# First second-half edge turn moved to the end of its tick, biases split before tick 0, three node units moved to earlier ticks

### What does this kernel compute?

```python
h = relu(layernorm(x))                       # x: 50000 x 64
agg = segment_sum(relu(h[src]), dst, 50000)  # 25000 edges, dst sorted
x1 = x + relu(relu((h + agg) @ W1 + b1) @ W2 + b2)
h = relu(layernorm(x1))
Q, K, V = relu(h @ Wq + bq), h @ Wk + bk, h @ Wv + bv   # 8 heads of 8
hidden = V * hopwise[0]
for hop in range(3):   # per node, messages of its edges
    if hop == 0:
        Kj  = relu(K[src] + edge_attr)
        M   = segment_sum(norm * outer(Kj, V[src]), dst)   # 8 x 8 x 8
    else:
        M   = segment_sum(norm * M[src], dst)
    H = Q . M;  H = H / max(1, |H| / sqrt(8))
    hidden = hidden + hopwise[hop + 1] * H
out = x1 + hidden
```

### What was edited?

Three things. The first edge turn of the second half is issued as the last work of tick 54 on TensorE, and its copy as the last of that tick on ScalarE, where both stood ahead of the node work of the tick. The split of the biases into three bf16 parts is done in seven operations plus one scaling before VectorE's first tick, where sixteen stood in tick 3; its loads come first, with a semaphore of their own, and the scaling of Wv stays in tick 3. The 49 node units start at the odd ticks 1 to 91 and at ticks 34, 42 and 50; ticks 93, 95 and 97 have none. Which rows of x a unit handles still follows its number in order.

```diff
--- before.py
+++ after.py
@@ -62,7 +62,7 @@
     if (g >= E0 + CU + 2 or (g - E0) % 3 == 1) and len(F_STEP) < CU + 7:
         F_STEP[g] = len(F_STEP) - 3
 END = max(F_STEP)
-DENSE_TICKS = [2 * m + 1 for m in range(DU)]
+DENSE_TICKS = sorted([34, 42, 50] + [2 * m + 1 for m in range(DU - 3)])
 NORMS = [(0, 1), (1, 2)] + [(u, min(u + 2, CU)) for u in range(2, CU, 2)]
 NORMED = [i + 1 for i, (lo, hi) in enumerate(NORMS) for u in range(lo, hi)]
 NORMS_AT = {hi - 1: (lo, hi) for lo, hi in NORMS}
@@ -248,7 +248,7 @@
         flr, fixs, endr = (sb(n, [HALF, 4, D], F32, s_a) for n in ("end_sums", "tile_fixes", "end_rows"))
         srow, gsel = ring("src_row", [P, EH * P], 3, s_a), ring("from_here", [P, EH * P], 2, s_a)
         brow, bparts, brest = (sb(n, [3, 4 * P], F32, s_a) for n in ("bias_rows", "bias_parts", "bias_rest"))
-        bpart = sb("bias_part", [3, 4 * P], BF16, s_a)
+        bhigh, bmid, blow = (sb(n, [3, 4 * P], BF16, s_a) for n in ("bias_high", "bias_mid", "bias_low"))
         endb, delta, dprev = (sb("tile_ends", [P, 2 * TILES], F32, s_a), sb("dst_steps", [P, T + 1], F32, s_a),
                               sb("dst_before", [P, T], F32, s_a))
         s_a.close()
@@ -330,7 +330,7 @@
         varred, rooted, scaled = sem("varred"), sem("rooted"), sem("scaled")
         normed_e, normed_d = sem("normed_e"), sem("normed_d")
         v_own, a_own = sem("vec_steps"), sem("act_steps")
-        endr_in = sem("endr_in")
+        small_in = sem("bias_then_end_rows_in")
         srow_in, drow_in = sems("srow_in", 3), sems("drow_in", 3)
         g_set, searched, counted, pos_set = sem("g_set"), sem("searched"), sem("counted"), sem("pos_set")
         ends_done, ends_out, ends_back, fixes, fixes_out, fixed = (
@@ -362,7 +362,7 @@
         row_put, x_steps, x_act, x_pe, x_put = sems("row_put", 3), sem("x_steps"), sem("x_act"), sem("x_pe"), sem("x_put")
         block = ctx.enter_context(nc.Block())
 
-        N_LOADS = 14
+        N_LOADS = 11
 
         def dense_rows(t, m):
 
@@ -424,12 +424,13 @@
                     sync.dma_start(x1x[:, :, :], by_slot(d_x1)[:, 0:2, :]).then_inc(x1x_in, 16)
 
             sync.dma_start(isrc[:, :], src_tm).then_inc(src_set, 16)
-            for to, what in ((dpm[:, :], dst_pm), (dprev[1:P, :], dst_pm[0:P - 1, :]),
+            for to, what in ((hopf[:, :], hopwise.unsqueeze(0).to_broadcast([P, HOPS + 1])),
                              (brow[:, :], biases.unsqueeze(0).to_broadcast([3, 4 * P])),
-                             (hopf[:, :], hopwise.unsqueeze(0).to_broadcast([P, HOPS + 1])),
                              (ident[:, :], mats[:, 0:P])):
+                sync.dma_start(to, what).then_inc(small_in, 16)
+            load_x(0)
+            for to, what in ((dpm[:, :], dst_pm), (dprev[1:P, :], dst_pm[0:P - 1, :])):
                 sync.dma_start(to, what).then_inc(loaded, 16)
-            load_x(0)
             load_srow(0)
             for to, what in ((tmf[:, :], dst_tmf), (endb[:, :], ends.unsqueeze(0).to_broadcast([P, 2 * TILES])),
                              (spm[:, :], src_pm), (wts[:, :], weights), (colc[:, :], cols),
@@ -458,7 +459,7 @@
                     sync.wait_ge(normed_e, AU)
                     for c in range(2):
                         for k, row in enumerate((0, VE - 1)):
-                            sync.dma_start(endr[:, 2 * c + k, :], ag[row:row + 1, c * HALF:(c + 1) * HALF, :]).then_inc(endr_in, 16)
+                            sync.dma_start(endr[:, 2 * c + k, :], ag[row:row + 1, c * HALF:(c + 1) * HALF, :]).then_inc(small_in, 16)
                 if g == B0 + 4:
                     sync.wait_ge(fixes_out, 1)
                     for c in range(2):
@@ -660,7 +661,7 @@
                         ins = normalise(qe, col, EH, lambda k: h0e[e % 4][:, k, :], lambda k: xb[:, 0, k, :])
                     ins.then_inc(normed_e, 1)
                 u = g - 5 - B0
-                if 0 <= u < AU:
+                if 0 < u < AU:
                     act.wait_ge(turned_e, u + 1)
                     wait(act, mm1_e, u)
                     act.activation(hT1e[:, :], pte[:, 0:W], ACT.Copy).then_inc(copied_e, 1)
@@ -706,6 +707,9 @@
                         act.wait_ge(edge_in[e % RI], edge_rows_in(e))
                     pb, some = xp[(es[0] + 1) % RE // 2], of_pair(es[0] + 1, es)
                     act.activation(pb[:, 1, some, :], pb[:, 0, some, :], ACT.Square).then_inc(squared_e, 1)
+                if g == B0 + 5:
+                    act.wait_ge(turned_e, 1)
+                    act.activation(hT1e[:, :], pte[:, 0:W], ACT.Copy).then_inc(copied_e, 1)
 
                 u = g - C0 - 1
                 if 0 <= u < CU:
@@ -815,6 +819,27 @@
                 if done is not None:
                     ins.then_inc(done, 1)
 
+            def turn_edges(u):
+
+                e = u + AU
+                ten.wait_ge(normed_e, e + 1)
+                ten.wait_ge(s_set, u + 1)
+                if u == 0:
+                    ten.wait_ge(fixed, 64)
+                    ten.wait_ge(counted, CU)
+                wait(ten, copied_e, u)
+                for j in range(EH // 2):
+                    c = slice(j * P, (j + 1) * P)
+                    ten.matmul(pte[:, c], h0e[e % 4][:, 2 * j:2 * j + 2, :], ident[:, :], start=True, stop=False,
+                               skip_group_check=True)
+                    for k in range(2):
+                        t = 2 * j + k
+                        ins = ten.matmul(pte[k * D:(k + 1) * D, c], ag[:, u * EH + t, :],
+                                         sel[u % 2][:, t * P:(t + 1) * P], start=False, stop=(k == 1),
+                                         skip_group_check=True)
+                ins.then_inc(turned_e, 1)
+
+            ten.wait_ge(small_in, 48)
             ten.wait_ge(loaded, 16 * N_LOADS)
             for g in range(END + 1):
                 u = g - 7 - B0
@@ -829,25 +854,8 @@
                     ten.wait_ge(copied_e, u + 1)
                     wait(ten, relued_e, u)
                     ten.matmul(pae[:, 0:W], W1, hT1e[:, :], start=True, stop=True).then_inc(mm1_e, 1)
-                u = g - 5 - B0
-                if 0 <= u < AU:
-                    e = u + AU
-                    ten.wait_ge(normed_e, e + 1)
-                    ten.wait_ge(s_set, u + 1)
-                    if u == 0:
-                        ten.wait_ge(fixed, 64)
-                        ten.wait_ge(counted, CU)
-                    wait(ten, copied_e, u)
-                    for j in range(EH // 2):
-                        c = slice(j * P, (j + 1) * P)
-                        ten.matmul(pte[:, c], h0e[e % 4][:, 2 * j:2 * j + 2, :], ident[:, :], start=True, stop=False,
-                                   skip_group_check=True)
-                        for k in range(2):
-                            t = 2 * j + k
-                            ins = ten.matmul(pte[k * D:(k + 1) * D, c], ag[:, u * EH + t, :],
-                                             sel[u % 2][:, t * P:(t + 1) * P], start=False, stop=(k == 1),
-                                             skip_group_check=True)
-                    ins.then_inc(turned_e, 1)
+                if 0 < g - 5 - B0 < AU:
+                    turn_edges(g - 5 - B0)
                 for e in ENDS_AT.get(g, []):
                     ten.wait_ge(normed_e, e + 1)
                     for k in range(EH):
@@ -917,6 +925,8 @@
                     ten.wait_ge(normed_d, m + 1)
                     wait(ten, copied1_d, m)
                     turn_dense(ptd, zd[m % 2], turned1_d)
+                if g == B0 + 5:
+                    turn_edges(0)
 
                 if g == 3:
                     ten.matmul(pprep[:, 0:P], dpm[:, 0:1].to_broadcast([P, P]), ident[:, :], start=True, stop=True)
@@ -1139,16 +1149,19 @@
 
             def prep_bias():
 
-                own.add(vec.tensor_scalar(Wv, Wv, hopf[:, 0:1], None, ALU.mult))
-                own.add(vec.tensor_scalar(brow[:, P:2 * P], brow[:, P:2 * P], hopf[0:3, 0:1], None, ALU.mult))
-                step(vec.memset(bparts[:, :], 0.0))
-                for k in range(3):
-                    step(vec.tensor_copy(bpart[:, :], brow[:, :]))
-                    step(vec.tensor_copy(brest[:, :], bpart[:, :]))
-                    own.add(vec.scalar_tensor_tensor(bparts[:, :], brest[:, :], ident[0:3, k:k + 1], bparts[:, :],
-                                                     ALU.mult, ALU.add))
-                    step(vec.tensor_tensor(brow[:, :], brow[:, :], brest[:, :], ALU.subtract))
-                vec.tensor_copy(b3[:, :], bparts[:, :]).then_inc(consts_set, 1)
+                vec.wait_ge(small_in, 48)
+                step(vec.tensor_scalar(brow[:, P:2 * P], brow[:, P:2 * P], hopf[0:3, 0:1], None, ALU.mult))
+                step(vec.tensor_copy(bhigh[:, :], brow[:, :]))
+                step(vec.tensor_tensor(brest[:, :], brow[:, :], bhigh[:, :], ALU.subtract))
+                step(vec.tensor_copy(bmid[:, :], brest[:, :]))
```

(13 more changed lines are left out.)

### What did one profiled run look like?

How to read it: one execution, slowest core, us unless ns; L and a number is a source line. 1 busy time by engine, 2 the same in 40 slices (tenths; PEclk the granted TensorE clock), 3 DMA queues, 4 the chain that set the end, 5 groups by cost and what they waited for, 6 DMA issues and landing times. The chain is left out here.

```text
span 1678.5 us, 21574 instructions
## 1 busy us (share of the span) xinstructions
PE 1293.5 (77%) x5794; PEld 791.8 (47%) x5794; DVE 1434.1 (85%) x2664; ACT 1009.5 (60%) x2692; POOL 1204.0 (72%) x1185
## 2 busy tenths in 40 slices
PE   3888888898899758887846777774777999777771
PEld 3666666666666535555522333332333444455551
DVE  6889988899999849999988999994556887899991
ACT  4998998699999835555534555553555655233330
POOL 7777777777775077777727777774777777777776
PEclk9999998999999878889867989987999999888885
DMA  5465544466666459999966888884354455466640
GB/s 134 104 129 118 128 127 114 134 162 169 163 163 149 111 145 336 332 318 330 332 227 243 297 303 310 304 301 153 96 160 143 143 149 148 130 179 175 170 134 16
DMA packets 281214, 313.80 MB, mean 187 GB/s; under 512 B 169009, under 2 KB 198569, under 8 KB 268550
## 3 DMA queue, kind: packets, MB, share of 16 engines
q1 hardware_dynamic: 224166, 246.39, 47.3%
q0 software_dynamic: 56928, 66.04, 15.5%
HBM read 214.54 MB, written 161.32 MB: 224 GB/s over the span
## 5 line engine op out<-in xcount | busy, mean ns | idle before, releaser
L981 PE MATMUL bank<-product,ident 128*128 128x512 f32 (+1 forms) x800 | 384.1, 637 | 136.4 <-DVE product L1373 136.4
L578 POOL DMA_INDIRECT state<-state_hop,slot_of_src x392 | 398.0, 1015 | 125.9 <-issue 108.1
L751 ACT ACTIVATE bank<-state,norm 128x512 f32<-128x512 f32 x392 | 251.1, 679 | 256.0 <-DMA state<-state_hop,slot_of_src 223.5
L1373 DVE TENSOR_TENSOR product<-bank,queries 128x512 f32<-128x512 f32 x392 | 261.0, 686 | 91.1 <-ACT bank L751 89.6
L981 PEld LDWEIGHTS bank<-product,ident 128*128 128x128 f32 x800 | 161.2, 207 | 357.6 <-issue 184.2
L554 POOL DMA_INDIRECT row_of_src<-node_rows,pos_int x196 | 195.7, 998 | 114.7 <-issue 57.6
L540 POOL DMA_INDIRECT x_edges<-in_x,dst_tiles x196 | 211.3, 1078 | 61.8 <-issue 58.5
L540 POOL DMA_INDIRECT x_edges<-in_x,src_tiles x196 | 199.1, 1016 | 62.6 <-issue 55.7
L594 POOL DMA_INDIRECT out<-rows,dst_out x196 | 193.6, 988 | 59.8 <-issue 57.6
L1371 DVE SCALAR_TENSOR_TENSOR acc<-acc,same_as_before,bank 128x512 f32<-128x512 f32 x196 | 144.9, 739 | 15.8 <-ACT bank L751 15.1
L1165 DVE SCALAR_TENSOR_TENSOR acc<-acc,same_as_before,bank 128x512 f32<-128x512 f32 x196 | 144.4, 737 | 0.0
(11 more groups left out here) (220 smaller groups left out, 2746.1 us busy)
## 6 DMA issues: line engine op xcount, KB each, us to landing
state_hop<-acc SPq DMA_DIRECT2D x98, 1024.0 KB, 4.6
x_nodes<-in_x SPq DMA_DIRECT2D x49, 256.0 KB, 4.1
src_row<-in_src_row SPq DMA_DIRECT2D x49, 256.0 KB, 3.7
out<-out_rows SPq DMA_DIRECT2D x49, 256.0 KB, 4.2
dst_row<-in_dst_row SPq DMA_DIRECT2D x49, 256.0 KB, 3.8
kv_rows<-kv SPq DMA_DIRECT2D x49, 256.0 KB
gg<-head_sums SPq DMA_DIRECT2D x98, 128.0 KB
kv_back<-kv_rows SPq DMA_DIRECT2D x49, 256.0 KB
```

Of the source, the lines that this page charges most:

```text
L578: pool.indirect_dma_start(out=mg[u % 4][:, k, :], out_offset=None, in_=d_m[hop - 1], in_offset=bass.IndirectOffsetOnAxis(ap=sidx[:, t:t + ...
L751: act.activation(pw[t % len(pw)][:, :], mg[u % 4][:, k, :], ACT.Copy, scale=wn12[:, t:t + 1]).then_inc(weighted, 1)
L981: ins = ten.matmul(ph[:, 0:k * D].rearrange("p (c j) -> p c j", j=HD), ident[:, :], part, start=(r == 0), stop=(r == HD - 1))
L1373: vec.tensor_tensor(ihj(pr[m % 2][:, u % 2 * EH + k, :]), ihj(pw[t % len(pw)][:, :]), over_j(Q[:, t, :]), ALU.mult).then_inc(multiplied, 1)
```

### What were the times without the change?

| what | value |
|---|---|
| median of 3 runs | 1678.81 us (1677.08 to 1679.23) |
| span of the profiled execution | 1678.5 us |
| VectorE (DVE) busy over the span | 1434.1 us (85%) |
| TensorE (PE) busy | 1293.5 us (77%) |
| ScalarE (ACT) busy | 1009.5 us (60%) |
| GpSimd (POOL) busy | 1204.0 us (72%) |
| last edge gather of the first stage issued at | 533.74 us |
| first gather of the next stage issued at | 590.47 us |
| single-unit statistics of edge unit 97 (tick 98) start at | 551.00 us |
| last output rows of a node unit (tick 108) start at | 588.05 us |

### Faster or slower?

Run time went up by 2.2%.

The change made the kernel slower: 1717.2 us (median of 4 runs, 1712.72 to 1722.67) against 1679.02 us before, a ratio of 1.0218 (95% interval 1.0196 to 1.024), some 37 us.

A forecast was written before the change was run, and what follows sets the result against it. VectorE was taken to bound the first stage after about 316 us: 19 - 4 - 5 = 10 us, less 1 us for the drain's waits, gives 9 us gain; forecast 1669.8 us, range 1662 to 1677 us.

The forecast's parts named there:

- 15 of the units' 19 us: Ticks 34, 42 and 50: of three node units' 19 us VectorE work, some 15 hide before 316 us, some 4 fall behind.
- the 11 idle us that the forecast counted on: Around the repair of the tile sums, 260 to 316 us: VectorE busy 44.91 of 56 us, so 11 us free.
- make the repair's idle time usable: Tick 54: with the turn moved last, its node work runs during the wait for the repair; no separate size given.
- the gathers set the pace: At the earlier bias work: gathers set the pace there, so nothing was counted for making the biases cheaper and earlier.
- the four statistics chains: Four even ticks get a statistics chain of their own, about 1.3 us each, 5 us together, taken off the gain.
- the priced 19 us: Late ticks: three node units removed, about 6.3 us VectorE work each; about 11 us in the drain, 8 just ahead.
- took off 1 us for this: The drain: it becomes bound by the waits from engine to engine, which takes 1 us off the gain.
- VectorE binds ticks 62 to 92: First stage after about 316 us: bound by VectorE, which waits 0.2 us in all between 316 and 535 us.
- The biases count for little: Bias work at the start: cheaper and earlier, but counted as nothing in the sum.
- The case that the forecast named as the strongest against it, 1684 us: Extra units delay VectorE and ScalarE before tick 54; late stage starts 20 us later, drain stays; about 1684 us; slower: 0.06.

### Why was the prediction wrong?

The forecast was 1669.8 us, faster; it came out at 1717.2 us, slower by 2.2%.

**The main cause.** The three node units put at ticks 34, 42 and 50 stretched the ticks 34 to 62 by 40 to 47 us (39.6 with the change of ticks alone, 46.5 in the changed kernel, two single traces), and leaving three units out at the end, in a kernel of its own, gave only about 10. With that change of ticks alone the kernel took 1714.3 us against 1681.8 (ratio 1.0206); with the turn and the biases alone it took 1678.4 us (ratio 0.9978).

**The step that failed first: that 15 of the units' 19 us could be hidden before 316 us.** The forecast priced the three units at 19 us of VectorE work, 6.3 us each, and took 15 of them for hidden around the repair of the tile sums and before it. VectorE was busy for 44.91 of 56 us around the repair and had about 1 us to spare in every pair of ticks before it, and the prediction took this for room. By the waits and the runs it was the loop's own latency: in nearly every pair of ticks VectorE waits about 1 us for ScalarE's square root (13 waits, 13.1 us, from 190 to 350 us in the kernel before), and ScalarE waits for TensorE (13 waits, 13.6 us). With the turn and the biases alone a lateness of 3.2 us at tick 33 is still 3.2 us at tick 41, so the ticks themselves make nothing up. The repair does, but little: there a lateness of 4.9 us at tick 49 was gone by tick 56, against the 11 idle us that the forecast counted on. With the new units the lateness grew through the repair instead: with the node ticks alone VectorE is 12.3 us late at tick 39, 13.0 at 41, 27.6 at 49, 39.3 at 56 and 44.0 at every tick from 61 to 92, 4.4 us of it from before the first extra unit. That the turn moved last would make the repair's idle time usable for the units did not show either: in the changed kernel, which has it, the lateness grew from 23.9 us at tick 49 to 36.6 at tick 56. Idle shares told nothing of slack here; slack is a wait for something that comes at its own time, and these waits moved with the work. That GpSimd waited for no buffer longer than 0.3 us at a time there did not mean that the gathers set the pace; they and the tick loop ran at the same rate, about 10.5 us for two ticks. In the changed kernel the gathers went on at that rate while the loop fell behind: the fiftieth unit was gathered at 269.4 us in place of 267.3, and tick 49 began 23.9 us later than before.

**The step that was missing: units one tick apart hold each other up.** A unit that starts at tick t does its second multiplication at t+3, and TensorE may write the result into its bank of PSUM, TensorE's result memory, only when VectorE has read the unit before it (x1, t+5). Two ticks apart these meet in one tick; one tick apart TensorE has to wait for VectorE's next tick, and ScalarE and VectorE then wait behind TensorE. In the changed kernel TensorE waited 14.7 us for it from 190 to 380 us, ScalarE 17.6 us. With the x1 of nodes moved to t+4 TensorE's wait was 2.1 us in place of 15.1, and the loss by the new ticks fell from 32.5 to 18.9 us. The Trainium skill, "PSUM — Partial Sum Buffer", section "Engine vs sequencer instructions", says that matmuls start and complete in program order and that the other engines' queues are strictly first in, first out; the trace agrees: while the held multiplication waits, from 213.05 to 216.07 us, TensorE runs nothing else.

**The clock.** In the changed kernel TensorE was idle for 3.02 us waiting for x1 at tick 37, and its clock then fell from the 2.4 GHz level towards 1.2; these are the stretches before, during and after (busy times of PE, PEld, DVE, ACT, POOL; then the granted clock).

```profile
208.00:213.00 5.00, 5.00 (x34) 3.58 (x32) 4.27 (x7) 4.52 (x14) 3.99 (x4) 1.00 0.59 135
213.00:218.00 5.00, 1.98 (x15) 1.60 (x15) 3.75 (x8) 1.49 (x8) 3.87 (x4) 0.95 0.61 133
218.00:225.00 7.00, 7.00 (x31) 5.93 (x30) 3.93 (x6) 4.48 (x16) 5.17 (x7) 0.55 0.45 101
225.00:232.00 7.00, 6.51 (x45) 4.99 (x44) 3.99 (x11) 6.89 (x23) 5.47 (x6) 1.00 0.49 126
```

From 213 to 218 us TensorE is busy for 1.98 of 5 us; from 218 to 225 us the granted clock is 0.55, the eight search matmuls take 2.99 us in place of 1.60, and it is back at 1.00 afterwards. In stretches of 2 us the granted clock is 0.50, its 1.2 GHz level, from 218 to 224 us. So a hold-up is paid twice, once as the wait and once as some slow microseconds. The Trainium skill, "TensorE: Matmul & The Clock Gate", Part 1, says that the throttled clock is the default and that activity releases it; the trace agrees, with 0.55 after the wait and 1.00 after some busy microseconds. From 190 to 350 us, which are not quite the same ticks, the mean granted clock is 0.95 in the kernel before, 0.82 in the changed one, 0.85 with the node ticks alone and 0.90 with x1 at t+4 as well. How much of the hold-up's 13 to 14 us, and of the rest of the loss, is the clock was not measured apart.

**What the rest of the 40 us is.** The hold-up is 13, the VectorE work of three units 19 (its operations take as long as the forecast priced them), the four statistics chains that the new ticks add about 6 by the trace of the kernel with the chains alone (the prediction said 5; the ratio gives 4 us with an interval from 0 to 8). The sum is argued: only the hold-up and the chains were tested by themselves, and that the 19 us count in full is not shown. The 2 us left are within the scatter of single traces, and so may be the 7 us by which the changed kernel lost more than the change of ticks alone.

**The gain at the end was half of the priced 19 us.** The forecast let VectorE set the time to the end, less 1 us. Leaving the last three units out gave 9.8 us (ratio 0.9942). The late ticks were bound by VectorE with ScalarE close behind, 109.56 us busy of 115 against 113.17; as VectorE's work shrank, its waits for ScalarE's square root rose from 4.0 to 11.2 us. The prediction took off 1 us for this; it was about 9, and 7.2 of them show as this wait.

**What held.** VectorE binds ticks 62 to 92: it waits for nothing there, and the lateness stays at 45.2 us to within 0.1. The biases count for little: a lead of 6.9 us at tick 4 is 1.2 us at tick 11. The case that the forecast named as the strongest against it, 1684 us, had the right kind (late ticks, nothing hidden) and too small a size, for want of the hold-up and with too large a gain at the end.

**What it was not.** GpSimd's wait of 36.9 us for the first x1 of edges (at 353.06 us in place of 316.44) looks like the cause, but with four more buffers for gathered edges in the changed kernel GpSimd's waits for x1 fell from 47.3 to 24.3 us in all and the time stayed, 1716.45 us (ratio 1.0215 to the kernel before).

### What carries over to other kernels?

As this kernel showed it: in a loop in which every engine walks a fixed order, idle time of the busiest engine is slack only if it waits for something with a clock of its own; if it waits for another engine of the same loop, extra work lengthens the loop. Before moving a pipelined unit to a new place, list for each single buffer which step of the older unit frees it and which step of the younger one writes it, and see that the distance between the units still leaves the first before the second. And price work that is taken away only down to the next engine's busy time plus the round trips, not at its own full duration.

### What did the runs show of the hardware?

After a stretch of 5 us with a TensorE wait of 3.02 us in it, the granted clock was 0.55 over the next 7 us, with 128x197 matmuls in groups of eight at 2.99 us in place of 1.60. The repair in the kernel before, where TensorE waits up to 4.5 us at a time, has the same mark: the stretches from 280 to 316 us are the only ones between 160 and 560 us with a granted clock clearly below 1.00 (0.76 over these 36 us).
